# Four slots for stacked keys and queries, V two slots and one step later, fillings made in attention's last steps

**Profiler page.** The page is one execution under the profiler, slowest core; times in us unless marked ns, Lnnn a source line. Parts: engine busy times, 40 slices in busy tenths (PEclk is TensorE's granted clock), DMA queues, the critical chain, the costliest instruction groups (busy, mean ns, idle before and its releaser), DMA issues.

```text
span 1075.4 us, 27655 instructions
## 1 busy us (share of the span) xinstructions
PE 843.5 (78%) x8966; PEld 679.0 (63%) x9061; DVE 792.4 (74%) x2040; ACT 652.4 (61%) x1587; POOL 698.3 (65%) x773
## 2 busy tenths in 40 slices
PE   2577888888888888888888898885699999999200
PEld 1345666666666666666666676653599999999200
DVE  5588899999999999999999999956222222222385
ACT  1336556665666656565656665544577777777377
POOL 5655366667666766676667666526377777778575
PEclk9679999999999999999999999987699999999655
DMA  2547455545554554455445544534423233321365
GB/s 57 116 91 150 80 114 127 115 93 121 127 111 93 125 126 105 101 127 126 96 106 126 122 95 111 132 111 141 106 78 85 82 81 81 84 78 54 120 201 170
DMA packets 143100, 117.39 MB, mean 109 GB/s; under 512 B 15104, under 2 KB 136208, under 8 KB 142960
## 3 DMA queue, kind: packets, MB, share of 16 engines
q1 hardware_dynamic: 132144, 95.00, 39.0%
q0 software_dynamic: 8640, 17.97, 5.7%
q10 hardware_dynamic: 2176, 2.64, 0.8%
HBM read 28.03 MB, written 24.31 MB: 49 GB/s over the span
## 4 chain that ended last, share of the span: by engine, by line
DVE 39%; PE 29%; issue 13%; POOL 9%; SPq 4%; DMA 3%; ACT 2%; DVEq 0%; ACTq 0%; POOLq 0%
PE ps_y L1509 12%; DVE row_max L729 10%; DVE rope_sin L765 4%; DVE row_max L732 4%; DVE parts L773 4%; POOL rope_sum L451 3%; DVE pick L826 3%; PE ps_h L1498 3%; PE ps_h L1497 3%; PE ps_h L1496 3%; DVE rope_cos L765 3%; SPq L347 2%; DMA q_stack<-parts 2%; POOL rstd L481 2%; PE ps_t L1483 2%
## 5 line engine op out<-in xcount | busy, mean ns | idle before, releaser
L586 ACT ACTIVATE p<-ps_exp 128x512 f32<-128x512 f32 x384 | 230.1, 601 | 247.0 <-PE ps_exp L1052 192.3
L451 POOL TENSOR_TENSOR rope_sum<-rope_cos,rope_sin 128x512 f32<-128x512 f32 x128 | 162.3, 1268 | 80.6 <-DVE rope_sin L765 75.7
L729 DVE TENSOR_REDUCE row_max<-ps_max 128x2 f32<-128x512 f32 x256 | 173.3, 679 | 22.7 <-PE ps_max L1029 22.7
L1436 DVE SCALAR_TENSOR_TENSOR dest<-xs,expert_no 128x2 int32<-128x2 f32 x71 | 34.8, 490 | 184.3 <-PE ps_y L1509 184.3
L1292 POOL DMA_INDIRECT y_dram<-ys,dest x142 | 137.7, 970 | 50.5 <-issue 44.3
L489 POOL DMA_INDIRECT xs_dram<-x_all,row_no x128 | 135.4, 1058 | 34.5 <-issue 31.3
L1027 PE MATMUL ps_max<-k_stack,q_stack 120*128 120x256 f16 x512 | 102.0, 281 | 47.6 <-DVE row_max L732 32.2
L1509 PE MATMUL ps_y<-w_sb,hid 128*128 x1136 | 138.4, 275 | 0.0
L1509 PEld LDWEIGHTS ps_y<-w_sb,hid 128*128 128x128 f32 x1136 | 132.3, 192 | 1.1 <-issue 0.3
L1339 ACT ACTIVATE hid<-ps_h,b_sb 128x256 f32<-128x256 f32 x284 | 111.3, 475 | 13.6 <-PE ps_h L1498 13.5
L458 POOL TENSOR_TENSOR parts<-rope_sum,parts 128x512 f16<-128x512 f32 x64 | 74.3, 1160 | 45.3 <-ACT parts L528 44.3
(11 more groups left out here) (186 smaller groups left out, 2012.9 us busy)
## 6 DMA issues: line engine op xcount, KB each, us to landing
k_stack<-parts SPq DMA_DIRECT2D x192, 128.0 KB
q_stack<-parts SPq DMA_DIRECT2D x192, 128.0 KB
xs<-xs_dram SPq DMA_DIRECT2D x71, 132.0 KB, 2.3
y<-y_dram SPq DMA_DIRECT2D x16, 512.0 KB, 4.1
k_stack<-parts SPq DMA_DIRECT2D x96, 64.0 KB
q_stack<-parts SPq DMA_DIRECT2D x96, 64.0 KB
x_in<-x SPq DMA_DIRECT2D x32, 128.0 KB, 3.7
out<-zo SPq DMA_DIRECT2D x16, 256.0 KB, 2.4
```

Of the source, the lines that this page charges most:

```text
L451: g.tensor_tensor(rope_sum[:, s], rope_cos[:, s], rope_sin[:, s], ALU.add if s else ALU.subtract).then_inc(sum_done, 1)
L586: a.activation(dst, ps_exp[:, u % 2], ACT.Exp, scale=SCALE).then_inc(exp_done, 1)
L729: v.tensor_reduce(row_max[:, b.par, 1, h:h + 2], ps_max[:, u % 2].rearrange("p (h t) -> p h t", h=2), AX.X, ALU.max).then_inc(max_done, 1)
```

**Timings so far.**

| | us |
|---|---|
| median of 3 runs (lowest, highest) | 1074.99 (1072.34, 1076.27) |
| the profiled execution, its own time | 1077.21 |
| its span in the trace | 1075.4 |
| busy: PE, DVE, POOL, ACT | 843.5, 792.4, 698.3, 652.4 |
| PE's waits for `q_stack<-parts`, 600 to 712 us: total, times | 3.9, 1 |
| first layer's weights (`w_raw<-w`): four issues from 711.87, issue to landing (median) | 5.7 |
| second layer's weights (`w_sb<-w`): issue to landing | 10.9 |
| fillings behind the experts' rows, SyncE's four of 132 KB: issue to landing (median) | 3.8 |

**Reference program.**

```python
def attn(x):                                     # 16 heads, 8 content + 32 rope dimensions
    kv_c = rmsnorm(x @ W_kv) * g_kv;  q_c = x @ W_q
    k = concat(heads(kv_c @ W_kdec), rope(heads(x @ W_krope)))
    q = concat(heads(q_c @ W_qdec), rope(heads(q_c @ W_qrope)))
    v = heads(kv_c @ W_vdec)
    p = softmax(where(causal, (q @ k.T) / sqrt(40), -inf))
    return merge(p @ v) @ W_o

def ffn(x):                                      # 8 experts of 128 -> 512 -> 128, each token to two
    probs = softmax(x @ gate_w.T);  top_w, top_i = top_k(probs, 2);  top_w /= top_w.sum() + 1e-9
    return sum_k(top_w[k] * (gelu(x @ w1[top_i[k]] + b1) @ w2[top_i[k]] + b2))

x = layernorm(x + attn(x))
out = layernorm(x + ffn(x))
```

**Patch.**

`k_stack` and `q_stack` have four slots. The queries of batch t+2 are stacked in step t, and then the keys of batch t+3, so that a batch's keys go out a step before its queries. V is made for batch t+1 instead of t+2 and has two slots, as have the negated maxima. The tiles of `Kept` lie in memory that attention uses: the filling in the first two slots of `k_stack`, the rest from `ssq` on. So GpSimd makes the fillings in steps 31 and 32, SyncE writes the spare rows behind the second layer's weights, and GpSimd waits for that write ahead of its other work of step 32. The second layer's weights now lie in the first two slots of `q_stack` and wait for the scores of batch 29 only.

```diff
@@ SyncE
                     if b := at(0):
                         wait(sp, neg_maxT_copied, b.idx + 1)
-                        sp.dma_start(q_stack[MROW:MROW + 1, b.slot], neg_maxT[:, b.slot]).then_inc(max_row_in[b.slot], 16)
+                        sp.dma_start(q_stack[MROW:MROW + 1, b.stack], neg_maxT[:, b.par]).then_inc(max_row_in[b.stack], 16)
                     if b := at(2):
-                        freed, k_hi, q_hi, pairs, contents = counts(
-                            sp, UNITS * (b.idx - RING + 1), 4 * b.idx + 2, 4 * b.idx + 4, 2 * b.idx + 2, b.idx + 1)
+                        wait(sp, exp_in, UNITS * (b.idx - SRING + 1))
+                        wait(sp, r_hi_made, 4 * b.idx + 4)
+                        wait(sp, c_lo_made, b.idx + 1)
+                        wait(sp, q_lo_made, 2 * b.idx + 2)
+                        for at_, part in enumerate((0, 1, 0)):
+                            stack(b, 1, q_stack, at_, part)
+                    if b := at(3):
                         sp.wait_ge(scale_row_in, 16)
-                        wait(sp, exp_in, freed)
-                        wait(sp, r_hi_made, k_hi)
-                        wait(sp, k_lo_made, pairs)
-                        wait(sp, c_lo_made, contents)
+                        wait(sp, exp_in, UNITS * (b.idx - SRING + 1))
+                        wait(sp, r_hi_made, 4 * b.idx + 2)
+                        wait(sp, k_lo_made, 2 * b.idx + 2)
+                        wait(sp, c_lo_made, b.idx + 1)
                         for at_, part in enumerate((0, 0, 1)):
                             stack(b, 0, k_stack, at_, part)
-                        wait(sp, r_hi_made, q_hi)
-                        wait(sp, q_lo_made, pairs)
-                        for at_, part in enumerate((0, 1, 0)):
-                            stack(b, 1, q_stack, at_, part)
-                    if (b := at(0)) and b.idx == 0:
-                        sp.wait_ge(spare_made, 2)
-                        sp.dma_start(xs_dram[E * room(N):].rearrange("(r p) c -> p r c", p=P),
-                                     kept.filling[:, :]).then_inc(spare_filled, 16)
                     if (b := at(0)) and b.idx == NB - 1:
-                        for s in range(RING):
-                            sp.wait_ge(stacked[s], STACK * len(range(s, NB, RING)))
+                        for s in range(SRING):
+                            sp.wait_ge(stacked[s], STACK * len(range(s, NB, SRING)))
+                        sp.wait_ge(v_copied, NB)
...
-                        sp.wait_ge(exp_in, UNITS * NB)
+                        sp.wait_ge(exp_in, UNITS * (NB - SRING + 2))
                         sp.dma_start(w2_sb[:, :, :, :], w2.rearrange("e (c p) d -> p e c d", p=P)).then_inc(w2_in, 16)
+                        sp.wait_ge(spare_made, 2)
+                        sp.dma_start(xs_dram[E * room(N):].rearrange("(r p) c -> p r c", p=P),
+                                     kept.filling[:, :]).then_inc(spare_filled, 16)
@@ GpSimd
-                g.memset(kept.filling[:, :, :], 0.0).then_inc(spare_made, 1)
...
+                def filling_of(part):
+                    if part == 0:
+                        pool.wait_ge(v_copied, NB)
+                        pool.wait_ge(exp_in, UNITS * (NB - SRING + 2))
+                        g.memset(kept.filling[:, :, :], 0.0).then_inc(spare_made, 1)
+                        g.memset(kept.zeros[:, :], 0.0).then_inc(filling_made, 1)
...
+                        pool.wait_ge(spare_made, 1)
+                    else:
+                        pool.wait_ge(spare_filled, 16)
+                    ids = g.iota(kept.filling[:, :, C:C + 1], pattern=[[2 * P, E * RB], [0, 1]],
+                                 base=2 * N if part else 2 * (N + E * RB * P), channel_multiplier=2,
+                                 allow_small_or_imprecise_dtypes=True)
+                    ids.then_inc(filling_made if part else spare_made, 1)
...
                 def step(at):
                     if b := at(3):
                         rstd_kv_of(b)
-                    if (b := at(-2)) and b.idx == 2:
-                        pool.wait_ge(spare_filled, 16)
...
+                    if (b := at(0)) and b.idx == NB - 1:
+                        filling_of(0)
+                    if (b := at(-1)) and b.idx == NB - 1:
+                        filling_of(1)
                     if (b := at(-3)) and b.idx == NB - 2:
                         scatter(b, 0)
                     if b := at(-2):
                         rstd1_of(b)
@@ TensorE
-                        if s == 9 and (b := at(2)):
-                            v_of(b, at(3) is not None)
+                        if s == 9 and (b := at(1)):
+                            v_of(b, at)
@@ the places
-        k_stack = sb("k_stack", [P, RING, H, T], F16)
-        q_stack = sb("q_stack", [P, RING, H, T], F16)
-        v_aug = sb("v_aug", [P, RING, RB, H // 2, 2 * VROW], F32)
+        k_stack = sb("k_stack", [P, SRING, H, T], F16)
+        q_stack = sb("q_stack", [P, SRING, H, T], F16)
+        v_aug = sb("v_aug", [P, 2, RB, H // 2, 2 * VROW], F32)
-        w2_sb = place_at("w2_sb", [P, E, HC, C], F32, starts["k_stack"])
+        w2_sb = place_at("w2_sb", [P, E, HC, C], F32, starts["q_stack"])
-        self.filling = sb("filling", [P, E * RB, ROWLEN], F32)
+        self.filling = place_at("filling", [P, E * RB, ROWLEN], F32, starts["k_stack"])
```

More of the change, by code:

```diff
@@ L30 @@
 RING = 3
+SRING = 4
 UNITS = 12
@@ L81, in __init__ @@
         self.idx, self.turn, self.slot, self.par = idx, turn, slot, par
+        self.lap, self.stack = idx // SRING, idx % SRING
 def wait(eng, sem, value):
@@ L127, in run_all, with attention @@
         step(lambda d: Batch(t + d, (t + d) // ring, (t + d) % ring, (t + d) % 2) if 0 <= t + d < nb else None)
-def attention(nc, ctx_sems, block, kept, sorted_logits, rstd1, next_row, x1_all, x, weights, tables, xs_dram,
+def attention(nc, ctx_sems, block, sorted_logits, rstd1, next_row, x1_all, x, weights, tables, xs_dram,
               w1, b1T, w2, b2):
@@ L142, in sb @@
             tile = ctx.enter_context(nc.sbuf_tensor(name, shape, dt))
[L143 removed]
+            starts[name] = (nc.sbuf_base - int(np.prod(shape[1:])) * BYTES[dt]) // 32 * 32
             return tile
@@ L150, in sem, with ring_sems @@
             return ctx_sems.enter_context(nc.semaphore(name))
-        def ring_sems(name):
-            return [sem(f"{name}{i}") for i in range(RING)]
+        def ring_sems(name, n=RING):
+            return [sem(f"{name}{i}") for i in range(n)]
         ps_max = psum("ps_max", [P, 2, 512], F32)
@@ L167, in attention @@
         causal_t = sb("causal_t", [P, 4, P], BF16)
-        neghalf = kept.neghalf
+        neghalf = sb("neghalf", [P, GT], F32)
         p1 = sb("p1", [P, H, P], F32)
@@ L180, in attention @@
         centred = sb("centred", [P, E], F32)
-        scaled = sb("scaled", [H, RING * T], F16)
+        scaled = sb("scaled", [H, SRING * T], F16)
         w_qkv = sb("w_qkv", [P, 2, QR + KR + E], F16)
@@ L236, in attention @@
         assert place_at.end <= starts["k_stack"]
-        w2_sb = place_at("w2_sb", [P, E, HC, C], F32, starts["k_stack"])
+        w2_sb = place_at("w2_sb", [P, E, HC, C], F32, starts["q_stack"])
+        assert place_at.end <= starts["q_stack"] + (SRING - 2) * H * T * 2
         b2_sb = place_at("b2_sb", [P, E, C], F32, starts["x_split"])
         assert place_at.end <= starts["x_gate"]
+        kept = Kept(place_at, starts, N)
         weights_in = sem("weights_in")
@@ L273, in attention @@
         q_lo_made = sem("q_lo_made")
-        stacked = ring_sems("stacked")
+        stacked = ring_sems("stacked", SRING)
         max_in = sem("max_in")
@@ L279, in attention @@
         neg_maxT_copied = sem("neg_maxT_copied")
-        max_row_in = ring_sems("max_row_in")
+        max_row_in = ring_sems("max_row_in", SRING)
         exp_in = sem("exp_in")
@@ L328, in wait_parts_free @@
             def wait_parts_free(eng, b):
[L330 to L333, removed]
+                wait(eng, stacked[(b.idx - 2) % SRING], STACK * ((b.idx - 2) // SRING + 1) if b.idx > 1 else 0)
             @block.sync
@@ L346, in stack @@
                         first = 3 * DC + 3 * (DR // 2) * half + at
-                        sp.dma_start(tile[first:first + 3 * (DR // 2) - 2:3, b.slot].rearrange("p (j g) t -> p j (g t)", j=8),
+                        sp.dma_start(tile[first:first + 3 * (DR // 2) - 2:3, b.stack].rearrange("p (j g) t -> p j (g t)", j=8),
                                      parts[:, b.par, side, part, 2 * half:2 * half + 2].rearrange("p g t -> p (g t)")
-                                     ).then_inc(stacked[b.slot], 16)
+                                     ).then_inc(stacked[b.stack], 16)
                     first = DC * at
-                    sp.dma_start(tile[first:first + DC, b.slot], parts[:, b.par, side, part, NG]).then_inc(stacked[b.slot], 16)
```

(89 more changed lines are left out.)

4 lines of the change are left out of this document (1 added, 3 removed).

**Forecast.** VectorE was taken to bound settled attention, and SyncE's queue the loop's two ends. Gains of 6 and 4 us less a price of 7 gave 3 us, so 1071.5 us was expected, range 1064 to 1080.

**Outcome.** Run time stayed within half a per cent, down by 0.33%.

The changed kernel takes 1071.2 us (median, 1068.37 to 1073.87) against 1074.89 us before: a ratio of 0.9967, 95% interval 0.9955 to 0.9978, so about 3.6 us less. The span of the profiled execution is 1070.7 us.

The account below looks back on a forecast made before the run.

Parts of the forecast that it names:

- The settled loop gains nothing: Attention's settled part: VectorE is busy 20.72 of 21 us per batch, so a queue can give nothing there.
- The start: Early steps: keys issued a step earlier give back VectorE's idle time, about 3 us in each of two steps, 6 us.
- The late wait: Near the end of attention's loop: one wait of 3.9 us for the landing of stacking transfers goes.
- The fillings at the start: Start of the kernel: the fillings made there were not on the path, so moving them frees nothing.
- The price: Loop's end: GpSimd waits, ahead of batch 30's rstd, for the spare filling queued behind the second weights; about 7 us lost.
- 6 + 4 - 7: Whole kernel: 6 us gained at the start, 4 near the end, 7 lost at the end; a gain of 3 us.

**Why the prediction was right in sum and where its steps missed.**

**The main cause.** GpSimd makes one `rstd` per batch, and its starts serve as a clock here. The kernel is 3.6 us faster because the key transfers of a batch go out a step ahead of its queries, so that in the few steps where SyncE's queue of 18 issues, and not VectorE, set the pace, TensorE no longer waits for their landing. That made nearly all of the 11.1 us gained by batch 29 (its `rstd` at 711.97 instead of 723.06). A new wait of GpSimd, 11.14 us for the landing of the spare filling, then made the larger part of the 7.1 us that were given back by the last `rstd` (741.29 instead of 745.28): from batch 29 to 31 the changed kernel takes 29.3 us, 23.7 with GpSimd's second filling step moved behind the last `rstd`, and the kernel before 22.2, so 5.6 of the 7.1. The other 1.5 are a row of negated maxima that lands late (below). Both halves were shown by undoing them. With the keys back in one run with the queries, four slots and all else kept, the first `rstd` came at 114.77 (114.97 before, 110.04 changed) and the late step, from batch 27 to 28, took 19.85 us (20.38 and 14.86); the kernel took 0.96% more than the one before, as the 7 us lost at the end remained and the 27 settled steps took 2.8 us longer. With that filling step moved and nothing else, the kernel took 0.96% less than the one before (ratio 0.9904), where the change as it was made took 0.33% less.

**The settled loop gains nothing: right.** VectorE is busy 20.7 of 21 us there in both kernels, and the 27 settled steps took 572.6 and 572.7 us.

**The start, about 3 us in each of two early steps, 6 in all: 4.9 measured, nearly all of it in one step.** The prediction took for TensorE's waits what the chain puts on the last transfer, 3.89 us before 86.4 and 4.71 before 107.5; that is the time from issue to landing, and TensorE works through part of it. Its own waits, in its timeline of the kernel before, were 0.79 and 2.96 us:

```profile
86.42 0.39 PE L1027 MATMUL ps_max<-k_stack,q_stack 120*128 120x256 f16 x2 [0.79 <-DMA q_stack<-parts]
...
107.53 0.61 PE L1027 MATMUL ps_max<-k_stack,q_stack 120*128 120x256 f16 x2 [2.96 <-DMA q_stack<-parts]
```

So the first of the two had under 1 us to give, and a thing that I had not looked at took it back. GpSimd is late with the low parts of the keys in step 0, so their nine issues run from 83.08 to 88.9 us, and the row of maxima, which goes in order behind them, is issued at 89.38 and lands 3.41 us later; TensorE waits 1.5 us for it. The negated maxima were 0.8 us ahead of the kernel before as the first wait ended, and 0.5 us ahead a step later. The rest of the 4.9 us came with the second wait: the 2.96 us themselves, and matmuls that ran slower right behind them (granted clock 0.65 from 107.5 to 111.5 us; 1.00 from 104 to 108 us in the changed kernel). Work moved earlier in this in-order queue stood in front of something else.

**The late wait, taken as 3.9 us: mis-sized, it was 6.3.** I took TensorE's wait for the landing, 3.90 us, as the whole of the term. The step from batch 27 to 28 went from 20.38 to 14.86 us, 5.5 us, and the next gained 0.8. In the kernel before, TensorE's first matmuls behind the 3.90 us took 0.60 us a pair, those at 707.83 us 0.38:

```profile
702.42 0.60 PE L1027 MATMUL ps_max<-k_stack,q_stack 120*128 120x256 f16 x2 [3.90 <-DMA q_stack<-parts]
...
704.79 0.63 PE L1027 MATMUL ps_max<-k_stack,q_stack 120*128 120x256 f16 x2
...
707.83 0.38 PE L1027 MATMUL ps_max<-k_stack,q_stack 120*128 120x256 f16 x2
```

These are timeline rows of TensorE before the change. The granted clock of 700 to 720 us was 0.83 there and is 1.00 in the changed kernel. How the 2.4 us beyond the wait divide between the slower matmuls and the rest was not measured.

**The fillings at the start, said to be off the path: wrong, though only 0.45 us of it lasted.** Clearing them stood in VectorE's way. Two engines' timelines of the kernel before, and VectorE's of the changed kernel:

```profile
11.73 1.91 POOL L432 MEMSET filling<- 128x2112 f32 x1
...
12.04 1.68 DVE L710 COPY w_kv_stack<-w_kv_split 64x128 f16<-64x128 f16 x1
```

```profile
11.15 0.27 DVE L722 COPY w_kv_stack<-w_kv_split 64x128 f16<-64x128 f16 x1
```

The same copy took 1.68 us while GpSimd cleared the filling, and 0.27 us without it; a cast to `w_qkv` shrank from 1.44 to 0.56 us, as `v_aug` with two slots is cleared sooner. The page "SBUF — State Buffer" of the Trainium skill, section "SBUF: two separate sides", says that VectorE and GpSimd share a pair of ports as an exclusive lock for a whole instruction, in certain VectorE modes; the trace agrees for these two (1.68 against 0.27 us, 1.44 against 0.56 us, and both ended within 0.1 us of the clearing beside them), and not every VectorE instruction beside a clearing is stretched. By 20 us the changed kernel was 2.3 us ahead (first `ms` at 20.31 instead of 22.60). Only 0.45 us of that outlived the first stacking, whose last transfer took 6.77 us to land instead of 5.05.

**The price, 7 us from the spare filling behind the second weights: right in sum, 7.1, of which 5.6 are that wait.** The prediction let the filling land at 741 us if nothing was gained ahead, and at 738 with the gain; but with the 10 us that it counted as gained by then that is 731, and its 7 us hold only against 741. (Its own terms, 722.58 + 2 + 10.9 + 4, add up to 739.5, and its 734.01 is the step ahead of the `rstd`, which stood at 734.31.) The filling landed at 730.4, which is 741.5 with the 11.1 us that had really been gained by then. The weights were issued at 714.11 and landed 12.4 us later instead of 10.9, and the filling 3.9 us behind them, where 4 had been counted. The `rstd` of batch 30 moved back by 7.8 us against its neighbour. That the order in the queue makes a good part of it was shown by exchanging the two issues: the filling then landed 10.6 us after its issue instead of 15.4, GpSimd waited 5.6 us, and the ratio fell to 0.9917. The page "DMA: Bandwidth & Descriptors" of the Trainium skill, section "Queues, rings and completion order", says that each DMA engine takes the descriptors of a ring in order; the trace agrees (15.4 us behind the weights, 10.6 ahead of them). The 4 us hold only behind the weights. The 1.5 us beyond the 5.6 were in no term of the prediction.

**What the sum owes to luck.** 6 + 4 - 7 was forecast; 4.9 + 6.2 - 7.1 was measured at the last `rstd` (the 6.2 are the late 6.3 less 0.1 in the settled steps), 4.0 us, and 3.6 in the medians. The start was taken 1.1 us too high, by a wait that was hardly there, and the late wait 2.4 us too low; and the 7 us of the price, taken from a landing that did not fit the gain, were met by a wait of 5.6 us and a late row of maxima that it had not counted.

**What stays open.** With GpSimd's wait off the path, the `rstd` of batch 30 still comes 12.7 us behind that of batch 29, against 11.25 before. TensorE waits 1.5 us there for the row of maxima of batch 31, which lands 3.2 us after its issue. That accounts for the difference: the first matmul that needs this row starts 1.37 us behind the `rstd` of batch 29 before the change and 2.81 us behind it here, and from that matmul to the `rstd` of batch 30 it is 9.88 us in both. TensorE before, and with GpSimd's second filling step moved:

```profile
724.43 0.39 PE L1050 MATMUL ps_exp<-q_stack,k_stack 121*128 121x256 f16 x2
```

```profile
714.52 0.39 PE L1062 MATMUL ps_exp<-q_stack,k_stack 121*128 121x256 f16 x2 [1.46 <-DMA q_stack<-neg_maxT]
```

This row lands 1.8 us after its issue before the change, and 3.0 to 3.4 us after it in every run with the change, also with the keys back in the queries' run. Holding back every transfer that follows it on SyncE's queue changed nothing (3.17 us), so the cause is not what comes behind it there.

**What to carry to other kernels.**

In a loop that one engine bounds, look for what a queue costs at the two ends, where that engine has less to do: here the run of issues plus the landing set the step there, and splitting the run over two steps removed that. When memory is made by moving work to a later place, ask which in-order engine will wait for that work and what stands ahead of it in its own queue; here putting one wait a step later was worth nearly twice the net gain (ratio 0.9904 against 0.9967). The time that a chain puts on a transfer is not a wait: 3.89 us of flight were 0.79 us of TensorE's time here. And a wait is not yet what its removal gives: TensorE's 3.9 us gave 6.3, with matmuls that ran slower right behind it, and GpSimd's 11.1 us gave 5.6, as VectorE's mean and variance, without that wait, kept GpSimd waiting 5.0 us anyway.

**What the runs showed of the hardware.**

A 64x128 copy of VectorE took 1.68 us beside a clearing by GpSimd and 0.27 us alone. An 8 KB row of one partition landed 1.8 us after its issue in the settled steps, and 3.2 us after it in the last one, with or without transfers behind it on its queue. SyncE's issue of the 1 MB filling took 7.37 us right behind that of the second weights and 0.43 us ahead of them, in the same kernel otherwise, and that of the weights 0.85 and 3.43 us; what held it there was not tried.
